# Two transformer layers on one core: work of the first batch moved into the last unit of each attention, and a comparison stage that starts batch by batch

## The chip, the core and the metric

The kernel runs on one core of one Trainium2 chip. Five engines work side by side, each with its own instruction stream: PE (TensorE, matrix products; its weight loads are shown as PEld), DVE (VectorE), ACT (ScalarE), POOL (GpSimd) and SP (SyncE, which here only issues DMAs). They wait for each other on semaphores. The metric is the time of one execution in microseconds (us), median of several runs.

## The reference

The program is a decoder of two layers on x of shape (2, 512, 256): 2 batches of 512 rows of 256 numbers. Each layer has a self attention, a cross attention to a context of 1024 rows and a feed-forward part, and each of the six parts is added to x and normalised over the row:

```python
def _layernorm(x, axis=-1, eps=1e-05):
    m = jnp.mean(x, axis=axis, keepdims=True)
    v = jnp.var(x, axis=axis, keepdims=True)
    return (x - m) / jnp.sqrt(v + eps)
...
    x = _layernorm(x + _L0_attn_ref(...))     # retention, rotary positions, group norm
    x = _layernorm(x + _L0_xattn_ref(...))    # softmax attention, 1024 keys      (attention 0)
    x = _layernorm(x + _L0_ffn_ref(...))      # 8 experts, two chosen, one shared
    x = _layernorm(x + _L1_attn_ref(...))     # softmax attention, 512 keys       (attention 1)
    x = _layernorm(x + _L1_xattn_ref(...))    # argmax over the context, then 512 (attention 2)
    x = _layernorm(x + _L1_ffn_ref(...))      # FP4 weights and activations
```

The cross attention of the second layer is unusual. Each row's projected query is compared with all 1024 context rows of its batch, the best one is gathered, and its key and value serve as that row's key and value:

```python
        qp = jnp.einsum('bld,ed->ble', q, Wq)
        scores = jnp.einsum('bld,bmd->blm', qp, kv)
        idx = jnp.argmax(scores, axis=-1)
        mem = jnp.take_along_axis(kv, idx[..., None], axis=1)
        mkv = jnp.einsum('bld,ed->ble', mem, Wkv)
        mk, mv = jnp.split(mkv, 2, axis=-1)
        ...
        attn = jax.nn.softmax(logits, axis=-1)
        out = jnp.einsum('bhlm,bmd->bhld', attn, mv)
        return jnp.einsum('bld,ed->ble', out, Wc)
```

## The kernel before

x lies in SBUF as 8 tiles of 128 rows; tiles 0 to 3 are the first batch, 4 to 7 the second. All order is written out by hand in one block per engine, with semaphores between them; nothing is scheduled by a tool.

**One attention.** There are 32 pairs of batch and head. They are worked off in 8 units of 4 (`quad` in the code, `QUADS` = 8). Units 0 to 3 belong to the first batch and 4 to 7 to the second. For one unit DVE first finds the row maxima (L1008) of scores that PE makes for that (L530); the negated maxima go through a DRAM scratch into three rows of the query stack. Then PE makes the scores again, transposed and with the maximum taken off, 512 columns at a time (L542), ACT takes the exponential of each (L1407), and PE multiplies four exponentials at a time with the values (L553) into one bank, `out_bank`. A unit has 16 such pieces with 512 keys and 32 with 1024. PE goes round in a fixed pattern of four scores and one round of values; three score banks lie between PE and ACT. In the last unit there are no maxima left to make, so PE has only this pattern. When a unit is done, ACT copies `out_bank` out (L1395), and SP stores the copy with two DMAs: the outputs to `oT` (L1751) and the row sums of the softmax beside them (L1754, or L1757 for the last two units). DVE inverts the sums (L1034 for the last two units, in four pieces), POOL multiplies (L1558) and counts `group_done`. A group is two units, 8 heads of one batch, so the heads of the first batch are complete two units before the end, and the last group of the second batch only after the last unit's stores and inverses.

**After one attention.** For attentions 0 and 2 PE multiplies the heads of each tile with an output matrix (`project_heads`, L583, two matmuls of 256 columns a tile); for attention 1 it only transposes them (L707). DVE adds each result to x (`add_bank`, L864) and takes the statistics (L832); after four tiles it makes mean and variance (L837), ACT takes the root (`roots`, L1345), and DVE inverts it (L842) and normalises the four tiles (L845). DVE's order at the end of `attention` (L997) is: statistics and normalisation of the first batch (`layernorm_start`, `half_normalised`), then the wait for the stores, then the four inverses. The second batch follows in `layernorm_end`.

**The comparison stage,** between attention 1 and attention 2. PE transposes the eight normalised tiles (`transpose_x(3)`, L331) and ACT copies them to `xT` (L1339). PE makes the queries of both batches (L715) from `xT` and the matrix Wq, which SP loads after the last stores of attention 1 (L1891). DVE copies them to `qt` (L1266) and splits them into three bf16 parts (`split`, L816, L818, L825). Then for each tile PE makes 1024 scores against the context in two banks (L722), ACT copies them to one of two `score_rows` (L1484), and DVE finds the maximum and its place (L1274, L1276). POOL gathers the chosen rows (L1663). The copy of a tile waits until the tile two before it has its place (L1482).

## Time and profile before

| | us |
|---|---|
| median of 3 runs | 1065.94 (1065.51 to 1069.66) |
| the profiled execution | 1066.52 |
| its span, first to last instruction | 1064.7 |
| PE busy | 897.7 (84%) |
| DVE busy | 703.7 (66%) |
| ACT busy | 432.9 (41%) |

Each line of a timeline gives the start and the length of an instruction, its engine, line, operation and tiles; in brackets stands how long the engine was idle before it and what ended that. `x16` at the end means that 16 such instructions were merged into one line, with the length from the start of the first to the end of the last. A float32 matmul shows as two records, a transposition as one. The granted TensorE clock (PEclk) is a share of 2.4 GHz; 0.50 is 1.2 GHz.

In that execution attention 0 runs from 193 to 381 us, attention 1 from 662 to 758 and attention 2 from 829 to 943; the comparison stage lies between the last two.

### The profile page before, as it was taken

How to read it: one execution, taken by the hardware profiler on the slowest of the kernel's cores; microseconds unless marked ns; L12 is line 12 of the kernel's file. 1: busy time of each engine (PE TensorE's matmuls, PEld its weight loads, DVE VectorE, ACT ScalarE, POOL GpSimd, SP SyncE). 2: the span in 40 equal slices, each digit the busy share in tenths (PEclk: the TensorE clock that was granted, in tenths of full speed). 3: DMA queues.
4: the chain of work that ended last, by engine and by line, in shares of the span. 5: the costliest groups of instructions: out<-in, count | busy, mean ns of one | idle time of the engine just before them, and what ended most of it. 6: DMA issues, size and time to landing. Idle time of an engine off the chain costs nothing. (4 is left out here: it accounts for less than half of the span.)

```text
span 1064.7 us, 12023 instructions
## 1 busy us (share of the span) xinstructions
PE 897.7 (84%) x4054; PEld 407.6 (38%) x4054; DVE 703.7 (66%) x1154; ACT 432.9 (41%) x832; POOL 138.9 (13%) x170
## 2 busy tenths in 40 slices
PE   6988898999999879799999524999686799965995
PEld 2565552222222245366667400222232122233663
DVE  4677787788888254136732695887466788659675
ACT  0200411588888933122221311777512177742122
POOL 2200230000000012300000750000123000012111
PEclk9986996799999988899999855999788599998898
DMA  8770268000023373211110265011121001110001
GB/s 279 203 239 10 48 156 161 8 3 8 23 73 110 98 283 139 74 40 50 41 49 30 80 145 176 9 26 26 55 76 49 9 10 25 25 35 1 1 1 40
DMA packets 73718, 77.52 MB, mean 73 GB/s; under 512 B 23239, under 2 KB 59529, under 8 KB 73001
## 3 DMA queue, kind: packets, MB, share of 16 engines
q1 hardware_dynamic: 71868, 72.45, 23.7%
q0 software_dynamic: 1792, 4.33, 1.3%
q8 instruction: 33, 0.54, 0.2%
q14 instruction: 25, 0.20, 0.1%
HBM read 40.08 MB, written 10.17 MB: 47 GB/s over the span
## 5 line engine op out<-in xcount | busy, mean ns | idle before, releaser
L1008 DVE TENSOR_REDUCE negmax<-row_banks 128x1 f32<-128x1024 f32 (+1 forms) x256 | 301.2, 1217 | 74.7 <-PE row_banks L530 74.7
L530 PE MATMUL row_banks<-arena 100*128 100x512 bf16 (+1 forms) x512 | 211.6, 434 | 47.6 <-DMA arena<-parts 24.2
L542 PE MATMUL act_bank<-arena 99*128 99x512 bf16 x512 | 193.5, 392 | 18.8 <-DMA arena<-max_scr 12.9
L530 PEld LDWEIGHTS row_banks<-arena 100*128 100x128 bf16 (+1 forms) x512 | 48.0, 102 | 219.1 <-DVE negmax L1008 155.4
L316 PE MATMUL row_banks<-arena,parts 128*128 (+1 forms) x324 | 92.3, 425 | 0.5 <-ACT parts L1362 0.5
L1407 ACT ACTIVATE pool<-act_bank,maskbias 128x512 f32<-128x512 f32 x128 | 81.3, 687 | 15.4 <-PE act_bank L542 15.0
L542 PEld LDWEIGHTS act_bank<-arena 99*128 99x128 bf16 x512 | 49.1, 99 | 100.2 <-ACT pool L1407 29.5
L1407 ACT ACTIVATE xT<-act_bank,maskbias 128x512 f32<-128x512 f32 x128 | 80.7, 690 | 10.7 <-PE act_bank L542 10.2
L1407 ACT ACTIVATE pool<-act_bank 128x512 f32<-128x512 f32 x128 | 70.3, 598 | 27.5 <-PE act_bank L542 27.2
L1407 ACT ACTIVATE xT<-act_bank 128x512 f32<-128x512 f32 x128 | 70.2, 606 | 17.7 <-PE act_bank L542 17.6
L553 PE MATMUL out_bank<-pool,arena 128*32 128x512 f32 x512 | 70.2, 621 | 0.4
L553 PE MATMUL out_bank<-xT,arena 128*32 128x512 f32 x512 | 68.2, 605 | 2.1 <-ACT xT L1407 2.1
L316 PEld LDWEIGHTS row_banks<-arena,parts 128*128 128x128 f32 x324 | 54.8, 191 | 16.7 <-issue 12.5
L864 DVE TENSOR_TENSOR x<-row_banks,x 128x256 f32<-128x256 f32 x48 | 20.0, 417 | 58.0 <-PE row_banks L316 41.4
L1212 DVE TENSOR_TENSOR pool<-row_banks,pool 128x512 f32<-128x512 f32 x23 | 15.9, 692 | 63.2 <-PE row_banks L316 63.2
L316 PE MATMUL row_banks<-xT,wmat 128*128 128x512 f32 x96 | 45.5, 634 | 10.1 <-DMA wmat<-in_ret_qk 8.7
L1543 POOL COPY arena<-arena 128x256 f32<-128x256 f32 (+1 forms) x24 | 11.7, 496 | 271.6 <-PE out_bank L553 266.8
L316 PE MATMUL act_bank<-arena,parts 128*128 x92 | 45.2, 615 | 1.1 <-ACT parts L1433 1.1
L1407 ACT ACT_TABLE_LOAD x3 | 3.8, 1283 | 97.4 <-PE act_bank L542 97.4
L1438 ACT ACTIVATE pool<-act_bank 128x512 f32<-128x512 f32 x23 | 13.7, 597 | 70.7 <-PE act_bank L316 70.7
L1588 POOL TENSOR_TENSOR parts<-pool,parts 128x512 bf16<-128x512 f32 (+1 forms) x22 | 25.7, 1170 | 98.2 <-DVE parts L825 98.2
L1369 ACT COPY arena<-act_bank 128x256 f32<-128x256 f32 x16 | 6.0, 372 | 79.3 <-PE act_bank L316 79.3
(218 smaller groups left out, 1218.9 us busy)
## 6 DMA issues: line engine op xcount, KB each, us to landing
arena<-parts SPq DMA_DIRECT2D x144, 128.0 KB, 2.4
arena<-in_w SPq DMA_DIRECT2D x26, 512.0 KB, 6.2
arena<-parts SPq DMA_DIRECT2D x24, 256.0 KB, 7.7
arena<-wmat SPq DMA_DIRECT2D x28, 128.0 KB
xs_scr<-in_zeros SPq DMA_DIRECT2D x1, 2944.0 KB, 12.6
parts<-xs_scr SPq DMA_DIRECT2D x23, 128.0 KB, 2.1
ys_scr<-pool SPq DMA_DIRECT2D x23, 128.0 KB, 1.7
arena<-in_table SPq DMA_DIRECT2D x4, 512.0 KB, 7.5
```

The lines of the kernel that those rows point to most:

```text
L316: last = pe.matmul(dst, l, r, start=(i == 0), stop=(i == len(pairs) - 1))
L530: last = pe.matmul(row_double[double % 2][:, half * 512:(half + 1) * 512], qstack[0:row_rows, u * T + t * P:u * T + (t + 1) * P], kstack[0 ...
L542: pe.matmul(act_bank[n % NS][:, :], kstack[0:KROWS - 1, keys_at(u, k * P, P)], qstack[0:KROWS - 1, u * T:(u + 1) * T], start=True, stop=Tr ...
L553: last = pe.matmul(out_bank[h * VW:(h + 1) * VW, :], quad_values[quad % 2][:, at:at + VW], weights[(quad * steps + k * QH + h) % 8], start ...
L864: emptied(dve.tensor_tensor(xt_(t), bank()[:, 0:D], xt_(t), ALU.add))
L1008: dve.tensor_reduce(negmax[:, d * columns:(d + 1) * columns], row_double[n % 2].rearrange("p (c n) -> p c n", c=columns), X_AXIS, ALU.max, ...
L1212: emptied(dve.tensor_tensor(hs[j % 2], bank()[:, :], hs[j % 2], ALU.mult))
L1369: act.copy(v0[:, b * H:(b + 1) * H, k, 0:HD], full[:, 0:D].rearrange("p (h d) -> p h d", h=H))
L1407: act.activation(weights[n % 8], act_bank[n % NS][:, :], ACT.Exp, bias=maskbias[:, at:at + 1] if i == 0 else 0.0).then_inc(sm["probs_ready ...
L1438: emptied(act.activation(hs[j % 2], bank()[:, :], ACT.Silu))
L1543: pool.tensor_copy(quad_values[quad % 2].rearrange("p (x two) -> p x two", two=2)[:, 0:each, 0], values[:, quad * each:(quad + 1) * each]) ...
L1588: pool.tensor_tensor(p[2][0:n, cols], ring[thirds[0] % len(ring)][0:n, :], p[1][0:n, cols], ALU.subtract).then_inc(ready, 1)
```

## The change

**In each attention** PE does the part of the first batch's four tiles inside the last unit, one tile after the second score of every fourth part of the unit (`ahead`): the projection for attentions 0 and 2, the transposition for attention 1. Before the first of them it waits for the maxima of the last unit. DVE's code in `attention` is the same; it meets its first four banks earlier. ACT takes the root for the first batch (`roots(ln, 0)`) after the last exponential and before it copies the last unit out. After attention 0 PE transposes the first batch's tiles before it projects the second batch's.

**In the comparison stage** PE transposes the first batch's tiles, makes the first batch's queries, then transposes the heads of the second batch, and compares tiles 0 and 1 at once. Then come the second batch's x tiles and queries, and the other tiles. ACT takes the root of the second batch after the score copies of tiles 0 and 1. DVE takes the first batch's queries out right behind the inverses, before the second batch's statistics, and spreads the splits: two after the second batch's normalisation, two between the first maxima.

What moves on PE at the end of attention 2 (scores are L542, rounds of values L553, projections L316 into `row_banks`, the next part's transpositions L331). Before:

```order
L542 MATMUL act_bank<-arena 128x512 x4
L553 MATMUL out_bank<-pool,arena 32x512 x4
L542 MATMUL act_bank<-arena 128x512
L553 MATMUL out_bank<-xT,arena 32x512 x4
L316 MATMUL row_banks<-wmat,arena 128x256 x16
L331 MATMUL act_bank<-cst,parts 128x128 x6
```

Now:

```order
L542 MATMUL act_bank<-arena 128x512 x3
L316 MATMUL row_banks<-wmat,arena 128x256 x2
L542 MATMUL act_bank<-arena 128x512
L553 MATMUL out_bank<-pool,arena 32x512 x4
L542 MATMUL act_bank<-arena 128x512
L553 MATMUL out_bank<-xT,arena 32x512 x4
L316 MATMUL row_banks<-wmat,arena 128x256 x8
L331 MATMUL act_bank<-cst,parts 128x128 x6
```

Of the 16 projection matmuls behind the unit 8 stay there; the others stand in it, two at a time, between the third and the fourth score of a round.

What moves on ACT at the end of attention 1 (exponentials, the copy of the last unit into `wmat`, the roots `sd`, the copies of the transposed x, the copies of the scores). Before:

```order
L1407 ACTIVATE xT<-act_bank 128x512 x4
L1395 COPY wmat<-out_bank 128x512
L1345 ACT_TABLE_LOAD
L1345 ACTIVATE sd<-meanvar,eps 128x4
L1339 COPY xT<-act_bank 128x2x128 x4
L1345 ACTIVATE sd<-meanvar,eps 128x4
L1339 COPY xT<-act_bank 128x2x128 x4
L1484 COPY arena<-act_bank 128x512 x16
```

Now:

```order
L1437 ACTIVATE xT<-act_bank 128x512 x4
L1374 ACT_TABLE_LOAD
L1374 ACTIVATE sd<-meanvar,eps 128x4
L1425 COPY wmat<-out_bank 128x512
L1368 COPY xT<-act_bank 128x2x128 x4
L1516 COPY arena<-act_bank 128x512 x4
L1374 ACTIVATE sd<-meanvar,eps 128x4
L1368 COPY xT<-act_bank 128x2x128 x4
L1516 COPY arena<-act_bank 128x512 x12
```

The table load and the first root have gone ahead of the unit's copy, and four score copies ahead of the second root.

What moves on PE behind attention 1 (heads L707, now L710; x tiles L331; queries L316 into `row_banks`; comparison L316 into `act_bank`; the gathered keys last). Before:

```order
L553 MATMUL out_bank<-xT,arena 32x512 x4
L707 MATMUL row_banks<-cst,arena 128x128 x16
L331 MATMUL act_bank<-cst,x 128x128 x16
L316 MATMUL row_banks<-xT,wmat 128x512 x8
L316 MATMUL act_bank<-arena 128x512 x32
L730 MATMUL row_banks<-cst,gath 16x128 x8
```

Now:

```order
L553 MATMUL out_bank<-xT,arena 32x512 x4
L331 MATMUL act_bank<-cst,x 128x128 x8
L316 MATMUL row_banks<-xT,wmat 128x512 x4
L710 MATMUL row_banks<-cst,arena 128x128 x8
L316 MATMUL act_bank<-arena 128x512 x8
L331 MATMUL act_bank<-cst,x 128x128 x8
L316 MATMUL row_banks<-xT,wmat 128x512 x4
L316 MATMUL act_bank<-arena 128x512 x24
L748 MATMUL row_banks<-cst,gath 16x128 x8
```

Two of the eight tiles (8 of the 32 comparison matmuls) now stand ahead of the second batch's x tiles and queries.

The diff:

```diff
--- before.py
+++ after.py
@@ -500,7 +500,7 @@
             mark["context_used"] = dr.n
             mark["values0"] = ar.n
-            def attention(i, keys):
+            def attention(i, keys, ahead):
                 sm = att_sems[i]
                 pieces, shared = keys // P, i == 2
@@ -568,6 +568,10 @@
                             elif quad:
                                 value_round(quad - 1, pieces - 1)
                         row_piece((quad + 1) * steps + LEAD + m)
+                        if quad == QUADS - 1 and m % (steps // TJ) == 1:
+                            if m == 1:
+                                pe.wait_ge(sm["row_free"], QUADS * steps // 2)
+                            ahead(m // (steps // TJ))
                 value_round(QUADS - 1, pieces - 1)
                 pe.wait_ge(sm["out_moved"], QUADS)
@@ -580,18 +584,18 @@
                 pe.wait_ge(att_sems[i]["group_done"], 8 if t < TJ else 13 + t - TJ)
-            def project_heads(i):
-                mark["projected", i] = dr.n + TT
-                for t in range(TT):
-                    heads_done(i, t)
-                    to_dve(lambda bank: chunks(bank[:, 0:D], [
-                        (heads(t, k), w(3)[:, k * D:(k + 1) * D]) for k in range(DC)]))
-            attention(0, S2)
-            project_heads(0)
+            def project(i, t):
+                heads_done(i, t)
+                to_dve(lambda bank: chunks(bank[:, 0:D], [
+                    (heads(t, k), w(3)[:, k * D:(k + 1) * D]) for k in range(DC)]))
+                mark["projected", i] = dr.n
+            attention(0, S2, lambda t: project(0, t))
             transpose_x(1, TJ)
+            for t in range(TJ, TT):
+                project(0, t)
             wait(pe, dve_free, dr.n - ND + 1)
             logits = dve_bank[dr.n % ND]
             for half in range(2):
@@ -699,8 +703,7 @@
                 transpose_tile(lambda c: xd[:, t * D + c * P:t * D + (c + 1) * P])
             pe.wait_ge(act_free, ar.n)
             mark["xT3"] = ar.n
-            attention(1, T)
-            for t in range(TT):
+            def transpose_heads(t):
                 heads_done(1, t)
                 def emit(bank):
                     for c in range(DC):
@@ -708,20 +711,35 @@
                     return last
                 to_dve(emit)
-            transpose_x(3)
+            attention(1, T, transpose_heads)
+            transpose_x(3, TJ)
             pe.wait_ge(wmat_in, 16 * 10)
-            for b in range(B):
-                queries(0, b)
-            pe.wait_ge(dve_free, dr.n)
+            queries(0, 0)
+            for t in range(TJ, TT):
+                transpose_heads(t)
+            pe.wait_ge(dve_free, dr.n - TJ)
             pe.wait_ge(ctx_in, 32)
             mark["argmax"] = ar.n
-            for t in range(TT):
+            def compare(t):
                 for n in range(S2 // 512):
                     at = (t // TJ) * S2 + n * 512
                     to_act(lambda bank: chunks(bank[:, :], [
                         (qt[:, k * N + t * P:k * N + (t + 1) * P], ctxT1[:, k * B * S2 + at:k * B * S2 + at + 512])
                         for k in range(DC)]))
+                mark["compared", t] = ar.n
+            compare(0)
+            compare(1)
+            transpose_x(3, TT, TJ)
+            queries(0, 1)
+            compare(2)
+            compare(3)
+            pe.wait_ge(dve_free, dr.n)
+            for t in range(TJ, TT):
+                compare(t)
             for b in range(B):
                 pe.wait_ge(gathered, 16 * TT)
                 def emit(bank):
@@ -730,8 +748,9 @@
                         last = pe.transpose(bank[0:HD, j * P:(j + 1) * P], gath[:, t * 2 * HD:t * 2 * HD + HD], ident)
                     return last
                 to_dve(emit)
-            attention(2, T)
-            project_heads(2)
+            attention(2, T, lambda t: project(2, t))
+            for t in range(TJ, TT):
+                project(2, t)
             def inputs(g):
@@ -1257,20 +1276,30 @@
                           wmat_ring)
                     split(xT[:, cols], [p[:, cols] for p in qparts], rot_scaled[:, c:c + 1], qparts_ready, wmat_ring)
             attention(1, T, 3)
-            layernorm_end(3, add_bank)
-            for b in range(B):
+            def take_queries(b):
                 for c in range(DC):
                     cols = slice(c * N + b * T, c * N + (b + 1) * T)
                     emptied(dve.tensor_copy(qt[:, cols], bank()[:, :]))
+            def split_queries(b, c):
+                cols = slice(c * N + b * T, c * N + (b + 1) * T)
+                split(qt[:, cols], [p[:, cols] for p in qparts], QK_SCALE, qparts_ready)
+            dve.wait_ge(att_sems[1]["group_done"], 4 * (GROUPS - 1))
+            take_queries(0)
+            layernorm_end(3, add_bank)
+            dve.wait_ge(dve_free, dr.n - TJ)
+            split_queries(0, 0)
+            split_queries(0, 1)
+            take_queries(1)
             own()
-            for b in range(B):
-                for c in range(DC):
-                    cols = slice(c * N + b * T, c * N + (b + 1) * T)
-                    split(qt[:, cols], [p[:, cols] for p in qparts], QK_SCALE, qparts_ready)
             for t in range(TT):
-                dve.wait_ge(act_free, mark["argmax"] + 2 * (t + 1))
+                if t in (1, 2):
+                    split_queries(1, t - 1)
+                dve.wait_ge(act_free, mark["compared", t])
                 step(dve.max(top8[:, :], score_rows[t % 2]))
                 sync()
                 dve.max_index(idx8[:, t * 8:(t + 1) * 8], top8[:, :], score_rows[t % 2]).then_inc(argmax_ready, 1)
@@ -1345,10 +1374,11 @@
...
-            def roots_and_transposes(k):
+            def roots_and_transposes(k, ahead=0):
                 for half in range(2):
-                    roots(k, half)
+                    if half >= ahead:
+                        roots(k, half)
                     for t in range(half * TJ, (half + 1) * TJ):
                         transposed(xT[:, :], t)
@@ -1383,7 +1413,7 @@
             roots_and_transposes(0)
             values0(S2 // P, B * S2 // P)
-            def attention(i, keys):
+            def attention(i, keys, ln):
                 sm = att_sems[i]
                 pieces = keys // P
                 steps = QH * pieces
@@ -1406,14 +1436,15 @@
                         at = (quad * QH + h) * pieces + k
                         act.activation(weights[n % 8], act_bank[n % NS][:, :], ACT.Exp,
                                        bias=maskbias[:, at:at + 1] if i == 0 else 0.0).then_inc(sm["probs_ready"], 1)
+                roots(ln, 0)
                 move_out(QUADS - 1)
             act.wait_ge(mask_ready, 1 + B)
             act.wait_ge(kparts_ready, 3 * DC * B)
-            attention(0, S2)
-            roots_and_transposes(1)
+            attention(0, S2, 1)
+            roots_and_transposes(1, 1)
             act.wait_ge(act_free, ar.n)
             def shared_gate(n):
@@ -1473,15 +1504,26 @@
                          xt_(t).rearrange("p (h d) -> p h d", h=H)).then_inc(values_ready, 1)
             act.wait_ge(qparts_ready, 3 * DC * B)
-            attention(1, T)
-            roots_and_transposes(3)
-            for t in range(TT):
+            attention(1, T, 3)
+            def compared(t):
                 if t >= 2:
                     act.wait_ge(argmax_ready, t - 1)
                 for n in range(S2 // 512):
                     emptied(act.copy(score_rows[t % 2][:, n * 512:(n + 1) * 512], bank()[:, :]))
+            for t in range(TJ):
+                transposed(xT[:, :], t)
+            compared(0)
+            compared(1)
+            roots(3, 1)
+            for t in range(TJ, TT):
+                transposed(xT[:, :], t)
+            for t in range(2, TT):
+                compared(t)
             act.wait_ge(att_sems[1]["values_placed"], QUADS)
             act.wait_ge(gathered, 16 * TT)
             for b in range(B):
@@ -1489,8 +1531,7 @@
                 act.copy(v1[:, b * H:(b + 1) * H, :, 0:HD],
                          gv.unsqueeze(1).to_broadcast([P, H, TJ, HD])).then_inc(values_ready, 1)
             act.wait_ge(kparts_ready, 4 * DC * B + B)
-            attention(2, T)
-            roots(4, 0)
+            attention(2, T, 4)
             roots(4, 1)
```

## Rows read from the trace of the kernel before

**Rows 1.** The timeline around the end of attention 2: start, length, engine, line:

```profile
942.18 0.59 ACT L1395 COPY wmat<-out_bank 128x512 f32<-128x512 f32 x1 [1.19 <-PE out_bank L553]
942.78 1.28 ACT L1345 ACT_TABLE_LOAD   x1
...
942.82 3.72 PE L316 MATMUL row_banks<-wmat,arena 128*128 128x256 f32 x16 [0.70 <-ACT wmat L1395]
943.30 0.60 SPq L1757 DMA_DIRECT2D arena<-wmat  x1
...
947.91 0.30 ACT L1345 ACTIVATE sd<-meanvar,eps 128x4 f32<-128x4 f32 x1 [3.85 <-DVE meanvar L837]
...
949.75 3.38 DVE L1034 RECIPROCAL arena<-arena 128x128 f32<-128x128 f32 x4
```

**Rows 2.** DMA issues: size, median us from issue to landing:

```profile
ys_scr<-pool SPq DMA_DIRECT2D x23, 128.0 KB, 1.7
...
wmat<-in_x_Wq SPq DMA_DIRECT2D x1, 256.0 KB, 2.9
wmat<-in_x_Wc SPq DMA_DIRECT2D x1, 256.0 KB, 3.1
```

**Rows 3.** The same timeline, one round of PE in the last unit of attention 2:

```profile
937.58 0.82 PE L542 MATMUL act_bank<-arena 99*128 99x512 bf16 x3
...
938.65 0.39 PE L542 MATMUL act_bank<-arena 99*128 99x512 bf16 x1 [0.26 <-ACT pool L1407]
...
938.97 1.07 PE L553 MATMUL out_bank<-pool,arena 128*32 128x512 f32 x8
```

**Rows 4.** ACT's timeline, a table load between two functions:

```profile
417.19 1.28 ACT L1428 ACT_TABLE_LOAD   x1
418.48 0.22 ACT L1428 ACTIVATE wmat<-wmat 128x16 f32<-128x16 f32 x1
```

**Rows 5.** The timeline of attention 0's last unit and what follows it:

```profile
369.22 0.39 PE L542 MATMUL act_bank<-arena 99*128 99x512 bf16 x1 [0.35 <-ACT xT L1407]
...
380.30 0.58 ACT L1395 COPY wmat<-out_bank 128x512 f32<-128x512 f32 x1 [1.18 <-PE out_bank L553]
...
387.87 3.38 DVE L1034 RECIPROCAL parts<-parts 128x128 f32<-128x128 f32 x4
...
397.92 1.95 PE L316 MATMUL row_banks<-wr,xT 128*128 128x8 f32 x16 [0.46 <-ACT xT L1339]
...
398.31 1.38 DVE L845 TENSOR_SCALAR x<-x,meanvar,rstd 128x256 f32<-128x256 f32 x4
...
399.73 0.63 PE L331 MATMUL act_bank<-cst,x 128*128 128x128 f32 x4
```

**Rows 6.** The timeline from the end of attention 1 to the comparison:

```profile
757.66 0.58 ACT L1395 COPY wmat<-out_bank 128x512 f32<-128x512 f32 x1 [1.19 <-PE out_bank L553]
...
758.30 1.09 PE L707 MATMUL row_banks<-cst,arena 128*128 128x128 f32 x8 [0.70 <-ACT wmat L1395]
...
764.30 3.38 DVE L1034 RECIPROCAL arena<-arena 128x128 f32<-128x128 f32 x4
...
775.14 8.32 PE L316 MATMUL row_banks<-xT,wmat 128*128 128x512 f32 x16 [0.46 <-ACT xT L1339]
...
784.24 10.57 PE L316 MATMUL act_bank<-arena 128*128 128x512 f32 x24 [0.78 <-DVE arena L1266]
```

**Rows 7.** DVE's timeline in the comparison stage:

```profile
784.22 0.43 DVE L816 TENSOR_SCALAR parts<-arena 128x512 bf16<-128x512 f32 x1
...
792.82 1.22 DVE L1274 MAX8 top<-arena 128x8 f32<-128x1024 f32 x1
...
795.41 1.23 DVE L1274 MAX8 top<-arena 128x8 f32<-128x1024 f32 x1
...
815.54 1.22 DVE L1276 FIND_INDEX8 idx<-top,arena 128x8 uint32<-128x1024 f32 x1
```

**Rows 8.** A stretch: busy us (x) of PE, PEld, DVE, ACT, POOL; clock, DMA:

```profile
770.00:774.00 4.00, 2.56 (x10) 1.47 (x11) 2.68 (x11) 1.91 (x6) 0.00 (x0) 0.50 0.00 0
```

## The prediction

> **What bounds the kernel now.** I read the chain of waits first, to see whether the three ends of an attention are on the path. They are: nothing else is in flight there. Then the timeline around each end shows which wait ends last. At the end of attention 2 [rows 1] the last unit is copied out at 942.77 (942.18 + 0.59), and only at 949.75 does DVE begin the four inverses on which everything of the second batch hangs. In between DVE does the first batch: it waits for PE's projections, adds, takes statistics, waits for ACT's root at 947.91 and normalises. The stores that the inverses need are long under way: the second is issued at 943.30, 0.53 after the copy. No row prints its landing, so I bound it by neighbours on the same queue [rows 2]: 1.7 us from issue for a store of the same size, 2.9 for the load of Wq that follows the same two stores after attention 1. I take 2.9. The inverses could then begin 3.43 after the copy instead of 6.98. The same reading gives 6.99 for attention 0 (380.88 to 387.87) [rows 5] and 6.06 for attention 1 (758.24 to 764.30) [rows 6]. So DVE's first-batch work is what ends last, and 3.6, 3.6 and 2.6 us are there to be had.
>
> Between attentions 1 and 2 the comparison begins at 784.24, 26 us after the copy [rows 6], because it waits for all eight tiles and both batches' queries. From then on DVE sets the end: the four splits from 784.22 to 792.82, then 2.59 us a tile (792.82 to 795.41), the last place found at 816.76 [rows 7].
>
> **What the change costs in the last unit.** Four tiles are put into PE's round. In a round of attention 2 [rows 3] three scores start at 937.58; the third leaves PE at about 938.2 (they follow each other by some 0.2), and the fourth starts at 938.65, when an exponential has made its bank free. That hole of 0.4 is where the tile goes. A projection tile takes 3.72 / 4 = 0.93 us [rows 1], with a weight load ahead about 1.0, so the fourth score is some 0.55 late. The values wait for it, the next score for the values and the next exponential for that score, so the round is late by as much. In the first round of attention 2 the three scores come at once, without the hole: 0.95. That is 0.95 + 3 x 0.55 = 2.6 us. In attention 0 the hole shows 0.35 of idle time [rows 5] and the tiles stand in every second round: 4 x 0.5 = 2.0. In attention 1 a tile is only transposed, 1.09 / 4 = 0.27 [rows 6], which the hole covers in three rounds of four: 0.3. Bounds for each projection tile: 0, if the banks between PE and ACT take it up, and 1.0, if nothing does.
>
> ACT's root now stands before the copy. The last exponential ends 1.19 before the copy starts [rows 1]; a table load of 1.28 and a root of 0.30 must go in there: 0.42 late, three times. DVE has the variances by then, since the fourth tile is made a round and more before the unit ends.
>
> A rule speaks against this place. [rows 4] show a function starting at 418.48 right behind a load of 417.19 + 1.28, and [rows 1] a load starting 0.01 after a copy, so a switch costs 1.3 here. The Trainium skill (ScalarE: Activation LUTs, What ACT_TABLE_LOAD costs) puts a drain of about 1.38 us on top of the 1283 ns of the load. By that rule each of the three copies would come another 1.38 later, and the sum would be 4.1 us smaller.
>
> **What it brings at the ends of attentions 0 and 2.** Inverses earlier by 3.56 - 2.0 - 0.42 = 1.1 us after attention 0, and by 3.55 - 2.6 - 0.42 = 0.5 after attention 2. Everything behind them moves along: POOL multiplies, PE projects, DVE adds; after attention 2 DVE goes on without a pause. The first batch's normalisation itself is covered: root and four tiles end before the stores land. If the projections cost nothing these become 3.1 each; if they cost 1.0 each, both turn to -0.9.
>
> After attention 0 there is one more term. The first normalised tile of the second batch exists at about 398.7 (398.31 and a quarter of 1.38), but its transposition starts at 399.73, behind the first batch's router products that hold PE from 397.92 to 399.87 [rows 5]. In the new order these products stand right behind the projections, while DVE still normalises. That is worth 1.0; the bounds are 0 and 1.5. SP's queue only moves: the loads of the experts behind the stores go 2.4 later and are needed much later.
>
> **What it brings in the comparison stage.** The copy after attention 1 ends 0.3 + 0.42 = 0.72 later, at 758.96. The inverses then run from 762.4 to 765.8. PE has transposed the first batch's x tiles by then and waits for Wc, whose issue stands behind two stores and Wq, about 1.75 after the copy, and which lands 3.1 later [rows 2]: 763.8. The first batch's queries are half of the 16 records of 8.32 us [rows 6], so 4.2 at that mixture of clocks and 6.9 if every record takes twice the 10.57 / 24 = 0.44 of the later ones. The clock behind attention 1 is 0.50 [rows 8], so I take 4.8, nearer to the mixture since those records also began cold: 768.6. DVE copies them out, 0.6; what is queued behind that wait on DVE is the second batch's statistics, and PE has the heads for them ready in the meantime (1.1). The comparison begins at 770, not 784.
>
> Two tiles at 8 x 0.44 = 3.5 end at 777.0. Here stands the new wait: ACT takes the second batch's root only after their copies, at 777.9, so DVE, done with the statistics before that, idles, and the second batch's x tiles wait with it. Normalising the first tile 0.6, transposing and copying four tiles 2.5 (an estimate: two pairs of 0.63 as in [rows 5] with a copy of 0.6 behind each), queries 3.5, a copy of 0.6: 785.1. Two splits go into that gap. Then DVE has eight tiles of 2.59 and two splits of at most 8.60 / 4 = 2.15; I take 1.8: 785.1 + 20.7 + 3.6 = 809.4. PE and the copies keep up except for a tile near the end, 0.8: 810.2. Against 816.76 that is 6.5 us. The bounds: 8 if the clock is up by the first queries, 4 if they run cold throughout and the splits take their full 2.15. All that follows (gathers, keys, attention 2) moves along.
>
> **The sum.** 1.1 + 1.0 + 6.5 + 0.5 = 9.1 us from the profiled execution's 1066.52, so 1057.4. That execution is 0.6 above the median of the runs, so I predict 1057.
>
> **Rivals.**
> - A dearer switch. Right behind exponentials ACT may need as long again as the load takes before the root can run: three times 1.28 on the path, 9.1 - 3.8 = 5.3 us, 1061.2. For it: no row shows a load straight behind an exponential. Against it: the two loads of [rows 1, 4]. Chance 0.07. (The skill's page named above has such a drain, of 1.38.)
> - The last units take it all back. If each projection tile costs its full 1.0, attentions 0 and 2 lose 2.0 + 1.4: 9.1 - 3.4 = 5.7 us, 1060.8; with no gain at the router products either, 1061.8. For it: the round is closed, PE to ACT to PE, with a hole of only 0.35 to 0.4. Against it: three banks. Chance 0.10.
> - A cold start of the comparison. The first two tiles run at the low clock: 7 us more before the root, and the stage gains nothing. 9.1 - 7 = 2.1 us, 1064.3. For it: the clock is 0.50 from 770 to 774 with PE busy 2.56 of 4 us [rows 8], and PE now idles before the queries. Against it: the same records came up to speed within 16 records before [rows 6]. Chance 0.09.
> - Slower. The comparison, now broken by waits for two score buffers, is given the low clock for good. Each tile on PE's path then costs 3.5 more. From three tiles the gain is gone, from five the kernel is slower by over 0.5%: with five 9.1 - 17.5 = -8.4, 1075. Against it: PE has over 3 us of work for each 2.59 of DVE's. Chance 0.04.
>
> **How the numbers follow.** The forecast keeps 0.70. Its own terms run from 0.2 + 0 + 4 (tiles at 0.75 each, no gain at the router) to 4.2 + 1.5 + 8 (tiles at 0.25), that is 4.2 to 13.7 us, or 1052 to 1062; the 0.30 of the rivals lies mostly at 1060 to 1064.5. With 2 in 10 left out the range is 1052.5 to 1062. About 0.5%, 5.3 us, is what a measurement of this kernel tells from no change: below 1060.6 it is faster. That takes in nearly all of the forecast, part of the second rival and little of the others: faster 0.76, within 0.5% 0.18, slower 0.06, which holds the fourth rival and a remainder for a cold clock in the router part.
>
> **What would show it.** In the changed kernel's profile the inverses begin about 3.4 us after the last unit's copy in all three attentions; the copy's wait behind the last exponential is 1.6 to 1.7 and not 3. The last unit of attentions 0 and 2 is longer by 2.0 and 2.6 us, that of attention 1 by 0.3. The first comparison matmul starts some 11 us behind the copy of attention 1, the second batch's root about 8 us later, and the last place is found about 51 us behind that copy instead of 58.5. The prediction is wrong if a last unit grows by more than 4 us, if the second batch's root comes more than 22 us behind the copy, or if the comparison's tiles take more than 4 us each on PE.

## The result and the profile after

The changed kernel takes 1056.6 us (median of four executions, 1055.6 to 1057.5) against 1066.0 of the kernel before beside it: a ratio of 0.990, 95% interval 0.9882 to 0.9918. The forecast was 1057. Its total was met; several of its terms were not, and that they nearly cancelled was luck.

Six of ACT's table loads stand at the same places of the program in every kernel here, and so cut each trace into the same stretches. The timeline of ACT in the changed kernel, these six loads only (start, length, engine, line):

```profile
192.56 1.28 ACT L1437 ACT_TABLE_LOAD   x1 [27.92 <-PE act_bank L542]
...
404.23 1.28 ACT L1454 ACT_TABLE_LOAD   x1 [6.94 <-PE act_bank L316]
...
657.61 1.28 ACT L1437 ACT_TABLE_LOAD   x1 [44.58 <-PE act_bank L542]
...
838.10 1.28 ACT L1437 ACT_TABLE_LOAD   x1 [25.16 <-PE act_bank L542]
...
954.48 1.28 ACT L1548 ACT_TABLE_LOAD   x1
...
1043.30 1.28 ACT L1374 ACT_TABLE_LOAD   x1
```

They are the first exponential of attention 0, the first gate of the shared expert, the first exponentials of attentions 1 and 2, the first gate of the FP4 feed-forward, and its last root. In the trace of before they stand at 192.91, 408.92, 662.00, 846.52, 964.15 and 1054.04. The differences of neighbours, in us, with those of four experiments told below (the last column runs to the end of the span):

| kernel | ahead | attention 0, router | experts | attention 1, comparison | attention 2 | FP4 | end |
|---|---|---|---|---|---|---|---|
| before | 192.9 | 216.0 | 253.1 | 184.5 | 117.6 | 89.9 | 10.7 |
| changed | 192.6 | 211.7 | 253.4 | 180.5 | 116.4 | 88.8 | 10.5 |
| ends only | 193.3 | 212.4 | 254.0 | 184.7 | 116.3 | 88.2 | 10.5 |
| stage only | 194.4 | 215.7 | 253.2 | 180.2 | 117.7 | 92.4 | 11.4 |
| stage only, again | 193.1 | 216.2 | 253.2 | 180.4 | 117.7 | 92.5 | 11.5 |
| stage and last | 192.6 | 216.0 | 252.9 | 180.6 | 116.3 | 88.8 | 10.5 |
| root between, kept busy | 193.0 | 211.8 | 253.5 | 173.9 | 116.3 | 88.8 | 10.5 |

Attention 0 with the router gives 4.3 us, the comparison stage 4.0, attention 2 1.2 and the FP4 part, whose code is the same, 1.1. The first column is untouched code; it shows what one execution differs from another by.

The timeline of the changed kernel around the end of attention 2, to be read against [rows 1]:

```profile
934.05 0.60 ACT L1437 ACTIVATE xT<-act_bank 128x512 f32<-128x512 f32 x1 [0.72 <-PE act_bank L542]
934.66 1.28 ACT L1374 ACT_TABLE_LOAD   x1
...
935.96 0.30 ACT L1374 ACTIVATE sd<-meanvar,eps 128x4 f32<-128x4 f32 x1
936.16 0.56 ACT L1425 COPY wmat<-out_bank 128x512 f32<-128x512 f32 x1
...
940.08 2.58 DVE L1053 RECIPROCAL arena<-arena 128x128 f32<-128x128 f32 x3 [2.20 <-DMA arena<-wmat]
```

The load starts 0.01 after the end of the last exponential, the root 0.02 after the load, and the copy 1.51 after the exponential where it was 1.19 [rows 1]. The inverses now wait for the stores, as the last bracket says, and begin 3.36 after the copy's end (936.72) instead of 6.98. The same after attention 0, against [rows 5]; the first four lines are rounds of its last unit, with one projection tile among them:

```profile
367.35 1.06 PE L553 MATMUL out_bank<-pool,arena 128*32 128x512 f32 x8
...
369.00 1.03 PE L316 MATMUL row_banks<-wmat,arena 128*128 128x256 f32 x4
...
370.18 1.07 PE L553 MATMUL out_bank<-xT,arena 128*32 128x512 f32 x8
...
372.67 1.06 PE L553 MATMUL out_bank<-pool,arena 128*32 128x512 f32 x8
...
381.62 0.57 ACT L1425 COPY wmat<-out_bank 128x512 f32<-128x512 f32 x1
...
385.65 3.39 DVE L1053 RECIPROCAL parts<-parts 128x128 f32<-128x128 f32 x4 [2.32 <-DMA parts<-wmat]
...
392.61 1.85 PE L316 MATMUL row_banks<-wr,xT 128*128 128x8 f32 x16
...
395.16 0.76 PE L331 MATMUL act_bank<-cst,x 128*128 128x128 f32 x4 [0.70 <-DVE x L864]
```

The round with the tile takes 2.83 (367.35 to 370.18), the next one without 2.49. The inverses begin 3.46 behind the copy. The first batch's router products (392.61 to 394.46) are now done before the second batch's first tile is normalised, so its transpositions (395.16) wait for DVE; before, these products held them up. The comparison stage, PE and the second batch's root, then DVE's last place, against [rows 6, 7]:

```profile
759.62 5.36 PE L316 MATMUL row_banks<-xT,wmat 128*128 128x512 f32 x8 [2.96 <-issue]
...
766.10 7.03 PE L316 MATMUL act_bank<-arena 128*128 128x512 f32 x16
773.65 0.30 ACT L1374 ACTIVATE sd<-meanvar,eps 128x4 f32<-128x4 f32 x1
774.67 0.76 PE L331 MATMUL act_bank<-cst,x 128*128 128x128 f32 x4 [1.53 <-DVE x L864]
...
776.85 5.29 PE L316 MATMUL row_banks<-xT,wmat 128*128 128x512 f32 x8 [0.46 <-ACT xT L1368]
...
794.37 10.57 PE L316 MATMUL act_bank<-arena 128*128 128x512 f32 x24 [0.35 <-ACT arena L1516]
...
805.66 1.23 DVE L1303 MAX8 top<-arena 128x8 f32<-128x1024 f32 x1 [0.88 <-ACT arena L1516]
...
807.01 1.22 DVE L1305 FIND_INDEX8 idx<-top,arena 128x8 uint32<-128x1024 f32 x1
```

The copy ends at 754.70. The comparison begins 11.4 behind it, the root is 18.95 behind it, the last place is found 53.5 behind it (58.5 before). Eight records of queries take 5.36 and then 5.29; warm, the same take 3.60 (below). The granted clock accounts for it (columns as in [rows 8]):

```profile
757.00:760.00 3.00, 0.38 (x1) 0.41 (x2) 1.94 (x3) 0.07 (x1) 0.55 (x2) 0.94 0.54 175
760.00:763.00 3.00, 3.00 (x4) 1.09 (x4) 1.45 (x2) 0.00 (x0) 1.26 (x3) 0.50 0.00 0
763.00:766.00 3.00, 2.78 (x13) 1.46 (x12) 1.67 (x3) 0.00 (x0) 0.00 (x0) 1.00 0.00 0
...
776.00:779.00 3.00, 2.54 (x6) 1.26 (x6) 2.92 (x4) 0.69 (x2) 1.27 (x1) 0.61 0.02 5
```

PE idles from 757 to 759.6, and when the queries come the clock falls to 0.50, the lower of its two levels (1.2 of 2.4 GHz); behind the wait for the root it falls again (0.61 from 776 to 779).

### The profile page after: what moved, and what is told of

Same layout as the page of the kernel before. It is cut to its first block and busy times, and to the rows that moved or that the text cites. A ratio compares the mean times of both kernels' runs of the same rounds, so it can differ in the third digit from the quotient of the medians.

```text
span 1053.8 us, 12026 instructions
## 1 busy us (share of the span) xinstructions
PE 894.2 (85%) x4054; PEld 404.9 (38%) x4054; DVE 702.0 (67%) x1154; ACT 432.6 (41%) x832; POOL 138.6 (13%) x170
## 5 line engine op out<-in xcount | busy, mean ns | idle before, releaser
L542 PE MATMUL act_bank<-arena 99*128 99x512 bf16 x512 | 193.3, 391 | 16.6 <-DMA arena<-max_scr 13.1
L316 PE MATMUL row_banks<-arena,parts 128*128 (+1 forms) x324 | 92.4, 425 | 0.5 <-ACT parts L1392 0.5
L542 PEld LDWEIGHTS act_bank<-arena 99*128 99x128 bf16 x512 | 49.1, 99 | 94.4 <-ACT pool L1437 26.3
L1437 ACT ACTIVATE xT<-act_bank 128x512 f32<-128x512 f32 x128 | 70.3, 606 | 18.8 <-PE act_bank L542 18.6
L553 PE MATMUL out_bank<-pool,arena 128*32 128x512 f32 x512 | 70.6, 624 | 0.3
L553 PE MATMUL out_bank<-xT,arena 128*32 128x512 f32 x512 | 68.2, 605 | 2.2 <-ACT xT L1437 2.2
L316 PEld LDWEIGHTS row_banks<-arena,parts 128*128 128x128 f32 x324 | 54.8, 191 | 16.9 <-issue 12.5
L316 PE MATMUL row_banks<-xT,wmat 128*128 128x512 f32 x96 | 47.4, 652 | 13.1 <-DMA wmat<-in_ret_qk 8.8
L316 PE MATMUL act_bank<-arena,parts 128*128 x92 | 45.2, 615 | 1.1 <-ACT parts L1464 1.1
L1437 ACT ACT_TABLE_LOAD x3 | 3.8, 1283 | 97.7 <-PE act_bank L542 97.7
```

The source lines that it names most:

```text
L316: last = pe.matmul(dst, l, r, start=(i == 0), stop=(i == len(pairs) - 1))
L542: pe.matmul(act_bank[n % NS][:, :], kstack[0:KROWS - 1, keys_at(u, k * P, P)], qstack[0:KROWS - 1, u * T:(u + 1) * T], start=True, stop=Tr ...
L553: last = pe.matmul(out_bank[h * VW:(h + 1) * VW, :], quad_values[quad % 2][:, at:at + VW], weights[(quad * steps + k * QH + h) % 8], start ...
L1437: act.activation(weights[n % 8], act_bank[n % NS][:, :], ACT.Exp, bias=maskbias[:, at:at + 1] if i == 0 else 0.0).then_inc(sm["probs_ready ...
```

## The experiments

**The parts alone.** Theory A takes each part's worth from the two traces; theory B takes the forecast's terms.

Ends only: in attention 1 the tiles are transposed behind the last unit and the comparison stands as before.

```
-            attention(1, T, transpose_heads)
+            attention(1, T, None)
+            for t in range(TT):
+                transpose_heads(t)
...
-            attention(1, T, 3)
+            attention(1, T, None)
+            roots_and_transposes(3)
```

> Attentions 0 and 2 as in the changed kernel (projections, adds, statistics and root inside the last unit), attention 1 and the comparison stage as before. Theory A, from the two traces: the first part is worth 4.4 us (routing begins 4.7 earlier, attention 1 begins its exponentials 4.4 earlier) and the last 2.3 (9.7 and then 10.7 earlier after attention 2, against 8.4 ahead of it), so 1066.0 - 6.7 = 1059.3, and the exponentials of attention 1 begin at 657.6 as in the changed kernel. Theory B, the forecast's own terms: 2.1 + 0.5 = 2.6, so 1063.4.

Measured: 1060.1 us, ratio 0.9944 (0.9928 to 0.9959): 6.0 us gained, near A's 6.7 and more than twice what the forecast had for these parts. The table's row shows 3.6 in attention 0, 1.3 in attention 2 and 1.7 in the FP4 part, and 0.9 given back among the experts.

Stage only: attentions 0 and 2 end as before.

```
-            attention(0, S2, lambda t: project(0, t))
+            attention(0, S2, None)
+            for t in range(TT):
+                project(0, t)
             transpose_x(1, TJ)
...
-            attention(0, S2, 1)
-            roots_and_transposes(1, 1)
+            attention(0, S2, None)
+            roots_and_transposes(1)
```

(and the same for attention 2)

> The complement: attentions 0 and 2 as before, attention 1 and the comparison stage as changed. Theory A, from the two traces: the stage with its last unit gives 8.4 - 4.4 = 4.0, so 1062.0. Theory B, the forecast's term for the stage: 6.5, so 1059.5. If the parts lean on each other (a clock or a queue carried from one to the next), the gains of the two kernels of this pair do not add to the 9.4 of the whole.

Measured: 1066.4 us (median of eleven executions, 1062.9 to 1068.7), ratio 0.9997 (0.9985 to 1.0008). Neither theory: the stage's trace is shorter by 4.3, as A has it, but nothing is left at the end. The table shows where 3.2 of it go: FP4 part and end take 103.8 instead of 100.6. The rest is within what one execution differs from another by. PE's clock at the first hidden tile there, in the kernel with the stage only:

```profile
982.00:986.00 4.00, 3.31 (x11) 2.57 (x11) 3.83 (x6) 1.30 (x5) 0.00 (x0) 0.50 0.00 0
986.00:990.00 4.00, 4.00 (x10) 2.25 (x9) 0.11 (x1) 0.00 (x0) 1.38 (x1) 0.50 0.00 0
990.00:994.00 4.00, 4.00 (x9) 2.46 (x9) 0.85 (x2) 0.46 (x1) 0.00 (x0) 0.56 0.01 2
```

and the same place in the kernel before, which there stands 3 us later:

```profile
985.00:989.00 4.00, 3.44 (x11) 2.62 (x12) 3.73 (x6) 1.15 (x4) 0.02 (x1) 0.50 0.00 0
989.00:993.00 4.00, 4.00 (x10) 2.39 (x9) 0.19 (x1) 0.00 (x0) 1.37 (x1) 0.55 0.00 0
993.00:997.00 4.00, 4.00 (x15) 2.53 (x14) 1.19 (x3) 0.90 (x2) 0.00 (x0) 1.00 0.01 2
```

The third row of the one has 0.56, that of the other 1.00: the low level lasts nearly 4 us longer at the same instructions. A second execution tells whether that belongs to the kernel, and a kernel with the end of attention 2 changed too (the diff above for attention 0 alone) what it hangs on:

> A second profiled execution of the kernel with the stage alone. Theory A: the long low clock behind attention 2 belongs to this kernel, and the stretch takes 74 to 75 us again. Theory B: it falls differently in each execution; the stretch then takes 71 to 73 and the span is 1062 to 1063.

> Attention 0 as before; attention 1, the comparison stage and attention 2 as changed. The stage alone moved the time by nothing, though its trace shows the stage 4.3 us shorter: there the stretch behind the last attention, from the first gate function to the last root but one, took 74.66 us, with the granted clock at 0.50 for 12 us around the first hidden tile, against 72.60 before and 71.53 in the changed kernel. Theory A: that stretch gets its low clock by how long PE idles behind attention 2, which the change of attention 2 shortens; here it takes 71 to 72 us and the total is 1066.5 - 4.3 - 2.3 = 1060. Theory B: the stage's gain is given back whenever attention 0 is as before: 1064 or more, and the stretch takes 74 to 75.

The second execution took 1066.4 and repeats the long FP4 part (92.5 and 11.5, its theory A). Stage and last together: 1059.5 us, ratio 0.9934 (0.9921 to 0.9948), FP4 back at 88.8, theory A. So the end of attention 2 is worth 6.7 us where the stage is changed (0.9997 to 0.9934), of which 1.4 lies in attention 2's own stretch and 4.5 in the two behind it (103.8 to 99.3). Shown: the loss sits there, comes again, and goes when attention 2's end is changed. Not shown: why the low clock lasts longer than in the kernel before, whose instructions behind attention 2 are the same. That stays open.

**The order behind attention 0.**

```
-            transpose_x(1, TJ)
             for t in range(TJ, TT):
                 project(0, t)
+            transpose_x(1, TJ)
```

> The changed kernel with one thing undone behind attention 0: the second batch's projections stand ahead of the first batch's transpositions again. From the inverses to the first routing step the changed kernel takes 14.93 us, the one before 17.39: 2.46 less, where the forecast had 1.0. Theory A: all of it comes from this order (the router's first products and the clock that PE has when it begins the projections): 2.46 lost, 1059.0. Theory B: the order gives the forecast's 1.0 or less, the rest is the clock of the projections, which stays: 1056.6 to 1057.6.

Measured: 1059.2 us, ratio 0.9924 (0.9909 to 0.9939), near A; the changed kernel's interval overlaps it. PE and the second batch's tiles in this run:

```profile
396.65 1.95 PE L316 MATMUL row_banks<-wr,xT 128*128 128x8 f32 x16 [0.46 <-ACT xT L1368]
...
398.46 0.63 PE L331 MATMUL act_bank<-cst,x 128*128 128x128 f32 x4
```

The router products again hold up the second batch's transpositions (398.46; DVE begins to normalise that batch at 397.05). From the inverses to the first gate it takes 20.1 us (387.35 to 407.47), the changed kernel 18.6, the one before 21.05: 1.5 is the order, 0.9 is left. That rest fits the projections, which take 5.80 and 5.53 here and in the changed kernel and 6.60 before, at a clock that is back sooner. But that it belongs to the change is not shown: in the run with the root between the tiles (below), whose code here is the changed kernel's, they took 6.73.

**The root ahead of the copy.**

```
-                roots(ln, 0)
                 move_out(QUADS - 1)
+                roots(ln, 0)
```

> The changed kernel with the first batch's root behind the last unit's copy again, in all three attentions. Theory A, from the trace: the copy follows the last exponential by 1.19 us instead of 1.51, the inverses begin 0.32 earlier three times, and the first batch's normalisation, now 1.9 later, still ends before the stores land: 1056.6 - 1.0 = 1055.6. Theory B: a switch of ACT's function behind exponentials holds the copy for a hidden drain as well: 1.7 earlier each, 1051.5. Theory C: the normalisation now ends last: no gain, 1056.6 to 1058.

Measured: 1056.2 us, ratio 0.9891 (0.9876 to 0.9906); not to be told from the changed kernel, so the total does not show A's 1.0. The timeline after attention 0:

```profile
382.65 0.58 ACT L1425 COPY wmat<-out_bank 128x512 f32<-128x512 f32 x1 [1.19 <-PE out_bank L553]
383.25 1.28 ACT L1374 ACT_TABLE_LOAD   x1
...
384.55 0.30 ACT L1374 ACTIVATE sd<-meanvar,eps 128x4 f32<-128x4 f32 x1
...
385.09 1.38 DVE L864 TENSOR_SCALAR x<-x,meanvar,rstd 128x256 f32<-128x256 f32 x4
386.68 1.76 DVE L1053 RECIPROCAL parts<-parts 128x128 f32<-128x128 f32 x2 [0.20 <-DMA parts<-wmat]
```

The copy waits 1.19 again, 0.32 less, and the normalisation now ends just before the stores land: DVE idles 0.20, not 2.3 (0.19 and 0.17 in the other two attentions), so C has no room either. Theory B, a hidden drain of some 1.4 us at each switch, has no room in these rows. The Trainium skill (ScalarE: Activation LUTs, What ACT_TABLE_LOAD costs) has 1283 ns for the load and a drain of about 1380 ns; the load's length agrees, and the drain does not show on the path of this kernel, neither behind a copy (0.02 from copy to load, 0.02 from load to root here) nor behind exponentials. The measurement decides.

**The new wait, and the clock.** Early second root: the root between the copies of tiles 0 and 1, the x tiles transposed on PE between these tiles, the queries of the second batch taken by DVE behind the second maxima.

```
             compare(0)
+            for t in range(TJ, TT):
+                pe.wait_ge(x_ready, 3 * TT + t + 1)
+                transpose_tile(lambda c: x[:, t * D + c * P:t * D + (c + 1) * P])
+            turned = ar.n
             compare(1)
-            transpose_x(3, TT, TJ)
+            pe.wait_ge(act_free, turned)
             queries(0, 1)
...
             compared(0)
-            compared(1)
             roots(3, 1)
             for t in range(TJ, TT):
                 transposed(xT[:, :], t)
+            compared(1)
```

> The changed kernel with the second batch's root between the first and the second tile's copies on ACT, its x tiles transposed between these tiles on PE, and the second batch's queries taken by DVE behind the second tile's maxima. Theory A: the wait for this root sets the stage; with it gone PE goes through transpositions, queries and eight tiles without a pause, about 34 us from the comparison's begin, and the last place comes some 49 us behind the copy instead of 53.5: 4.4 us less, 1052.2. Theory B: DVE is full in the stage but for that wait, and the last three tiles are PE's in any case: at most 1.5 less, 1055.

Measured: 1054.2 us, ratio 0.989 (0.9874 to 0.9907); the stage takes 177.6 instead of 180.5. Half of what A had. PE in that run:

```profile
771.92 0.76 PE L331 MATMUL act_bank<-cst,x 128*128 128x128 f32 x4 [1.53 <-DVE x L868]
...
773.78 5.40 PE L316 MATMUL act_bank<-arena 128*128 128x512 f32 x8
779.01 3.60 PE L316 MATMUL row_banks<-xT,wmat 128*128 128x512 f32 x8
```

PE idled for the normalised tile, and the next eight records took 5.40 instead of 3.60. Left in the changed kernel's PE order, with only ACT's and DVE's order altered, tile 1 covers the root:

```
             compared(0)
-            compared(1)
             roots(3, 1)
+            compared(1)
...
-                if t in (1, 2):
-                    split_queries(1, t - 1)
+                if t == 2:
+                    take_queries(1)
+                    own()
+                if t in (2, 3):
+                    split_queries(1, t - 2)
```

> The changed kernel with only two places altered: ACT takes the second batch's root between the copies of the first and the second tile, and DVE takes the second batch's queries behind the second tile's maxima; PE's order stays as in the changed kernel. Theory A: in the run with the early second root PE idled 1.53 us ahead of the x tiles and then lost the clock (second tile 5.40 instead of 3.60); here the second tile covers the root, so PE runs from the comparison's begin to the last tile without a pause: 3.5 + 3.5 + 1.5 + 3.6 + 20.8 = about 33 us and 3.3 more to the last place, 48 us behind the copy, 2.5 less than there: near 1051.5. Theory B: the clock falls all the same, or the maxima are late: 1054, as there.

Measured: 1052.5 us, ratio 0.9857 (0.9842 to 0.9872); the last place 48.8 behind the copy (805.84 after 757.06), and the second queries took 3.70. Nearer to theory A; the stage takes 175.5.

Warm queries: six matmuls that nobody reads, where PE waits for Wc, in the changed kernel; and three of them in the kernel with the root between the tiles.

```
             transpose_x(3, TJ)
+            wait(pe, dve_free, dr.n - ND + 1)
+            for _ in range(6):
+                pe.matmul(dve_bank[dr.n % ND][:, :], ident, xT[:, 0:512], start=True, stop=True)
             pe.wait_ge(wmat_in, 16 * 10)
```

> The changed kernel with six matmuls of 128x512 on the transposed x tiles, whose result nobody reads, where PE waits for Wc behind attention 1. Theory A: the granted clock falls to 0.5 at the queries because PE idles 2.96 us before them; kept busy, PE has it at 1.0, the eight records take 3.5 instead of 5.36, and the comparison and all behind it come 1.8 earlier: 1054.8. Theory B: the clock falls anyway, or the added matmuls hold up the queries as much as they help: 1056.6 or a little more.

> The same, with three of the unread 128x512 matmuls ahead of the first queries (in the run with six they took 6.85 us and made the queries start 4 us late, but these then took 3.60). Theory A: three take 2.6 to 3.5 us from 757.5 on, so the queries start at most 0.5 late and take 3.6 instead of 5.36: the comparison begins about 10 us behind the copy instead of 11.4, and the total is 1.3 to 1.8 below the run without them. Theory B: three are too few to bring the clock back before the queries end: no gain, or up to 0.5 lost.

Six: 1056.8 us, ratio 0.9925 (0.9905 to 0.9946), no gain; four executions of six lie at 1055.6 to 1057.1, two at 1060.8 and 1061.3. The six took 6.85 us, so the queries began at 764.18, but then took 3.60: B's result, and of A's mechanism the warm queries. The clock in that run and in the one with three, at the same instructions 0.24 us apart (six first):

```profile
757.00:759.00 2.00, 1.54 (x3) 0.84 (x3) 0.49 (x1) 0.45 (x2) 0.00 (x0) 0.50 0.78 255
...
757.00:759.00 2.00, 1.54 (x5) 0.71 (x5) 0.28 (x1) 0.68 (x2) 0.00 (x0) 1.00 0.72 218
```

With six the clock was down already (0.50) when the unread matmuls began, 0.46 us behind the transpositions; with three it stayed at 1.00. So the clock can fall without the idle time for Wc, and filling that time does not always keep it up. Nor does the wait for the root by itself bring it down: the run with six still has it, PE idles the same 1.53 us ahead of the second batch's tiles, and yet the second queries took 3.70, at a clock of 1.00 throughout. In the six other traces with this wait (the changed kernel, both traces of the stage alone, stage and last, project first, late root) they took 5.2 to 5.4. What the seventh had different is not shown.

Three: 1050.3 us, ratio 0.9838 (0.9825 to 0.9852), 2.2 below the same kernel without them. PE in that run:

```profile
757.74 2.84 PE L719 MATMUL row_banks<-xT,cst 128*128 128x512 f32 x6 [0.46 <-ACT xT L1372]
760.41 3.60 PE L316 MATMUL row_banks<-xT,wmat 128*128 128x512 f32 x8
...
765.13 7.03 PE L316 MATMUL act_bank<-arena 128*128 128x512 f32 x16
...
774.76 3.70 PE L316 MATMUL row_banks<-xT,wmat 128*128 128x512 f32 x8 [0.46 <-ACT xT L1372]
778.30 20.76 PE L316 MATMUL act_bank<-arena 128*128 128x512 f32 x48
```

The comparison begins 9.8 behind the copy (755.30), and PE goes through. The gain is theory A's and a little more than its 1.3 to 1.8. The Trainium skill (TensorE: Matmul & The Clock Gate, HAM oscillation — how this bites in real kernels) tells of a wait for a transfer between two pieces of matmul work that makes the second start at the low clock. The changed kernel's 5.36 behind 2.96 us of idling and the 3.60 without it are of that kind; the run with six, low without such a gap, is not.

Two more places of the same sort, both on top of that kernel: two unread matmuls ahead of attention 0's last projections, then also five behind the FP4 part's second up projection.

```
             transpose_x(1, TJ)
+            for _ in range(2):
+                pe.matmul(dve_bank[dr.n % ND][:, :], ident, xT[:, 0:512], start=True, stop=True)
...
                 up(t)
+                if t == 1:
+                    for _ in range(5):
+                        pe.matmul(dve_bank[dr.n % ND][:, :], ident, wguT[:, 0:512], start=True, stop=True)
```

(each with the wait for its bank, as above)

> The kernel of the root between the tiles with three unread matmuls ahead of the first queries, and two more such matmuls in attention 0's end, between the first batch's transpositions and the second batch's projections, where PE idles 3.1 us and the clock is at 0.5. Theory A: PE has the clock back at the projections: they take 3.7 to 4.5 instead of 5.53, and the total falls by 1.2 to 1.8 below that kernel's 1050.3: 1048.8. Theory B: while the low clock lasts, two matmuls take 3.5 and hold the projections up by 0.4: 1050 to 1050.7.

> The same as the run before it, with five more unread matmuls behind the second tile's up projection, where PE idles 5.1 us before the third group of inputs and then works at 0.5 for some 8 us (two transposed groups and the first down projection 5.36 instead of 3.05). Theory A: the low clock there is on the path, since DVE waits for that tile: 2 to 3 us less than the run before it, about 1046.3, and the first two hidden tiles stand 12 us apart on POOL instead of 14.5. Theory B: DVE is the bound there: no gain.

Two places: 1050.0 us, ratio 0.9838 (0.9825 to 0.9851), the same as with one. The projections take 3.71 instead of 5.53, but the unread ones ahead of them took 3.62 and held them up: theory B. Three places: 1051.7 us, ratio 0.9852 (0.9836 to 0.9868): two executions at 1050.0 and 1050.2, two at 1053.2; the profile is of one of the latter. PE there:

```profile
760.90 5.25 PE L722 MATMUL row_banks<-xT,cst 128*128 128x512 f32 x6 [0.46 <-ACT xT L1379]
765.99 3.60 PE L316 MATMUL row_banks<-xT,wmat 128*128 128x512 f32 x8
...
967.40 4.46 PE L802 MATMUL row_banks<-parts,cst 128*128 128x512 f32 x10
...
975.29 3.05 PE L791 MATMUL row_banks<-arena 128*128 128x256 f32 x12 [0.77 <-ACT arena L1501]
```

The FP4 part does as theory A says: the first down projection takes 3.05, and the stretch 85.8 us instead of 88.6. But the three matmuls ahead of the queries, whose code is that of the run before, this time met the low clock: 5.25 instead of 2.84, so the queries began 2.8 later behind the copy, and the last down projection took 5.78 instead of 4.5 in the changed kernel. What was gained at one place was lost at two others.

## Why the prediction was right, and where it was not

- The wait that ends last (inverses 3.43 behind the copy): 3.46, 3.36 and 3.36. Right in all three attentions.
- Root ahead of the copy, 0.42 each: 0.32 (1.51 against 1.19), and the run with the late root shows the same 0.32. The dearer switch is refuted.
- The last units, forecast 2.0, 2.6 and 0.3 longer without the root. In attention 2 the time from the load to the copy's end grew from 96.25 to 98.62 us (838.10 to 936.72): 2.37, less 0.32 is 2.05. In attention 0, from the load at 192.56 to 382.19, 1.66 more than before, so 1.3 here; eight other runs with this last unit give 1.0 to 2.6, 2.1 in the middle, with the root. In attention 1 97.09 against 96.24: 0.85, so 0.5. The rounds show it without that spread: one with a projection tile is 0.34 longer in attention 0 (2.83 against 2.49) and 0.43 in attention 2 (2.83 against 2.40 before), where the forecast had 0.5 and 0.55. The place held, the sizes are a fifth to a third smaller than forecast for the projections, and a projection costs less than half of its 1.0. The rival in which the last units take everything back is refuted.
- Attention 0, 1.1 + 1.0 = 2.1: mis-sized, 4.3 in the stretch: 1.9 at the inverses (6.99 less 3.46 and 1.66) instead of 1.1, 1.5 for the order of the router instead of 1.0, and 0.9 beside, which in these traces goes with the clock at the projections and for which the forecast had no term.
- The comparison stage, 6.5: mis-sized, 4.0. Its begin (11 predicted, 11.4), the root (19, 18.95) and the new wait behind it came as told. The step that failed is the second queries: 3.5 predicted, 5.29 measured, at a low clock (0.61 from 776 to 779). The wait for the root was foreseen as DVE's; that PE could lose its clock behind it was put at nothing in the sum. Without the wait they take 3.70 (root between), but once also with it (six unread matmuls), so the wait is not shown to be the whole cause. The rival of a cold start named that mechanism for the two tiles ahead of the root, which ran warm (7.03); it struck the queries on either side. The last two tiles, which wait for PE, cost 1.6 (0.75 and 0.88 of DVE's idle time), not 0.8. Together 2.6; the splits give back 0.5 (two of 1.53 instead of 1.8), and about the difference between 51 and 53.5 is left.
- Attention 2, 0.5: 1.2 in its stretch, since the last unit cost 2.05 and not 2.6 and the root 0.32 and not 0.42. What no term had is the part behind it, where the clock is low for a shorter or longer time: 1.1 in the FP4 stretch, and more where only the stage is changed.
- The sum. The shortfall of 2.5 in the stage and the surplus of 2.2 in attention 0 nearly cancel, which the forecast had no reason to expect; attention 2 and FP4 add 1.8. The two profiled executions are 10.9 apart (spans 1064.7 and 1053.8), the medians 9.4. The terms are not independent either: by their ratios the stage alone moves the total by nothing, the two ends alone by 6.0, both by 10.7, and the intervals leave 1 to 2 us on each.

## What to carry to other kernels

Where an engine's first-half work is queued between the last unit and a store that is already under way, put that work into the last unit: here, with three banks between PE and ACT, a projection tile of 1.03 us made its round 0.34 to 0.43 longer. When a reordering leaves PE a new gap, price the work behind the gap at both clock levels, and look for a piece of later work (here the second tile) that can cover it before adding matmuls that nobody reads. Judge a change by the whole time and by stretches of the trace together: a stage that was shorter by 4.3 us came with 3.2 us more in a later part, over a hundred microseconds on, where the clock was low for longer.

## What the runs showed of the hardware

An idle time of PE of only 1.53 us, with light work ahead of it (0.47 us busy from 770 to 772 in the run with the early second root, at a clock of 1.00), was followed by 0.55 from 774 to 776. The same 1.53 us in the run with six unread matmuls was followed by 1.00. At the same instructions, 0.24 us apart, the clock from 757 to 759 was 0.50 in one run and 1.00 in another, and the same three unread matmuls took 2.84 us in one run and 5.25 in another: one profile does not tell whether a gap costs the clock. Why it falls in the one and not in the other is not shown. And the FP4 part took 88.2 to 92.5 us with the same instructions (without the run that adds matmuls to it), where the rows compared above differ in the clock.
